# Row turns ahead of head products, a new placement of fillers, and two token tiles on ScalarE, in an attention kernel with a mixture-of-experts layer

**Trace summary.** How to read it: one execution, slowest core, us unless ns; L and a number is a source line. 1 busy time by engine, 2 the same in 40 slices (tenths; PEclk the granted TensorE clock), 3 DMA queues, 4 the chain that set the end, 5 groups by cost and what they waited for, 6 DMA issues and landing times.

```text
span 271.9 us, 4527 instructions; the slowest of 8 cores (269.6 to 271.9 us)
## 1 busy us (share of the span) xinstructions
PE 257.8 (95%) x1509; PEld 205.8 (76%) x1509; DVE 217.9 (80%) x622; ACT 157.3 (58%) x389; POOL 164.7 (61%) x118
## 2 busy tenths in 40 slices
PE   8979799897999999999999999999999999999983
PEld 7767576565676667788888888888888888888972
DVE  4988799799685536767987987987988888889476
ACT  2388597967769765735634644653653663655502
POOL 3497400513502750798597597687878959639982
PEclk9999799999999999999999999999999999999998
DMA  4700000020000201210201202112022003100000
GB/s 126 228 25 2 0 0 4 0 80 0 0 2 0 80 1 62 96 59 18 81 16 61 78 4 77 44 36 77 3 75 80 0 0 108 51 0 0 0 2 19
DMA packets 3480, 10.84 MB, mean 40 GB/s; under 512 B 385, under 2 KB 898, under 8 KB 3330
## 3 DMA queue, kind: packets, MB, share of 16 engines
q1 hardware_dynamic: 3312, 10.49, 12.1%
q10 hardware_dynamic: 146, 0.07, 0.1%
HBM read 10.43 MB, written 0.13 MB: 39 GB/s over the span
## 4 chain that ended last, share of the span: by engine, by line
PE 68%; DVE 15%; POOL 8%; issue 4%; ACT 3%; DMA 1%; POOLq 0%; DVEq 0%; ACTq 0%
PE psum L864 14%; PE psum L866 13%; PE psum L865 13%; PE psum L992 8%; PE psum L1079 5%; DVE max_pad L1267 5%; PE psum L1062 4%; PE psum L883 4%; PE psum L932 2%; POOL p_sum L438 2%; POOL wo_lo L395 2%; POOL part L421 1%; DMA x_all<-in_x 1%; PE psum L849 1%; POOL p_sum L441 1%
## 5 line engine op out<-in xcount | busy, mean ns | idle before, releaser
L622 ACT ACTIVATE prod<-psum,gates 128x128 f32<-128x128 f32 x192 | 54.8, 371 | 50.0 <-PE psum L866 50.0
L1292 DVE SCALAR_TENSOR_TENSOR v_f<-psum,gates,v_f 128x128 f32<-128x128 f32 x256 | 69.6, 342 | 6.0 <-PE psum L866 6.0
L864 PE MATMUL psum<-wv_hi,x_hi 128*128 128x512 f32 x128 | 56.3, 439 | 0.1
L866 PE MATMUL psum<-wv_lo,x_hi 128*128 128x512 f32 x128 | 50.5, 394 | 0.0
L865 PE MATMUL psum<-wv_hi,x_lo 128*128 128x512 f32 x128 | 50.3, 393 | 0.0
L1267 DVE TENSOR_REDUCE max_pad<-psum 128x1 f32<-128x1024 f32 x32 | 38.4, 1217 | 6.8 <-PE psum L883 6.4
L669 ACT ACTIVATE prob<-psum 128x512 f32<-128x512 f32 x64 | 34.7, 603 | 11.7 <-PE psum L1079 11.4
L1290 DVE TENSOR_SCALAR v_f<-psum,gates 128x128 f32<-128x128 f32 x64 | 19.5, 346 | 23.2 <-PE psum L866 22.6
L421 POOL TENSOR_TENSOR part<-prod 128x768 f32<-128x768 f32 x16 | 29.5, 1843 | 10.4 <-ACT prod L622 10.4
L390 POOL TENSOR_TENSOR wv_lo<-raw_v,wv_hi 128x1024 fp32r<-128x1024 f32 x8 | 19.2, 2403 | 23.9 <-ACT wv_hi L585 14.8
L438 POOL TENSOR_TENSOR p_sum<-prob 128x1024 f32<-128x1024 f32 x8 | 19.1, 2382 | 21.3 <-ACT prob L689 15.9
(11 more groups left out here) (167 smaller groups left out, 482.8 us busy)
## 6 DMA issues: line engine op xcount, KB each, us to landing
raw_v<-in_wv SPq DMA_DIRECT2D x8, 512.0 KB, 3.8
raw_o<-in_wo SPq DMA_DIRECT2D x7, 512.0 KB, 3.8
wqk_s<-in_wqk SPq DMA_DIRECT2D x1, 1024.0 KB, 6.5
x_all<-in_x SPq DMA_DIRECT2D x2, 256.0 KB, 3.5
raw_v<-in_wo SPq DMA_DIRECT2D x1, 512.0 KB, 5.7
w_in_s<-in_w_in SPq DMA_DIRECT2D x1, 256.0 KB, 5.0
out<-acc SPq DMA_DIRECT2D x1, 128.0 KB, 1.9
rest_s<-in_rest_in SPq DMA_DIRECT2D x1, 69.0 KB, 1.9
```

Source lines behind the costliest of these rows:

```text
L622: ins = act.activation(prod[:, t, e, :], bank[:, e * P:(e + 1) * P], ACT.Copy, scale=gates[:, col:col + 1])
L864: pe.matmul(bank, l_hi, r_hi, start=True, stop=False)
L866: return pe.matmul(bank, l_hi, r_lo, start=False, stop=True)
L1292: ins = dve.scalar_tensor_tensor(out=outs[side], in0=src, scalar=g, in1=outs[side], op0=ALU.mult, op1=ALU.add)
```

**Starting point.**

| | us |
|---|---|
| time, median of 3 (lowest to highest) | 273.38 (273.22 to 273.74) |
| profiled execution, its own time | 273.72 |
| span of its slowest core | 271.9 |
| TensorE (PE) busy | 257.8 (95%) |
| VectorE (DVE) busy | 217.9 (80%) |
| ScalarE (ACT) busy | 157.3 (58%) |
| GpSimd (POOL) busy | 164.7 (61%) |

**Computes.**

```python
xn = layernorm(x)                                  # x: (2, 1024, 128)
# first layer: 16 heads of width 8, rotary turns on q and k
q, k, v = rotate(xn @ wq.T + bq), rotate(xn @ wk.T + bk), xn @ wv.T + bv
y1 = softmax(q @ k.T / sqrt(8)) @ v  @ wo.T + bo
# second layer: 8 heads of width 128, 8 experts, 2 chosen per token and head
gate_v, gate_o = top2_gates(xn, sel_v_w), top2_gates(xn, sel_o_w)   # sigmoid, top 2, normalised, scaled
q, k = xn @ q_w[h].T, xn @ k_w[h].T
v    = sum_e gate_v[e] * (xn @ v_w[h, e])
ctx  = softmax(q @ k.T / sqrt(128)) @ v
y2   = sum_he gate_o[h, e] * (ctx[h] @ o_w[h, e])
out  = x + y1 + y2
```

**Modification.** Three things are altered. First, of the first four token tiles, VectorE normalises two and ScalarE the other two, as x * rstd + offset, for which VectorE computes the offset. Second, at beats 6, 14 and 22 TensorE turns the next group's maxima into rows ahead of that beat's two head products and no longer behind them. Third, the placement of fillers: gate parts, second-layer items, divisions ("B") and key and query moves get beats listed one by one, the items between the first ten maxima are reordered ("W", ScalarE's spread of two groups' queries, comes three maxima later and the forms "F" one or two), the rounding of the first expert weights moves to other beats, and the rounding of xs_hi moves from before the beats to beat 9, with GpSimd's memset of its first row behind the first weight split.

```diff
+SCALED = (0,)
-EARLY, LATE, GATE_PACE = 17, 20, 1.15
-GATE_SKIP, GATE_AHEAD = 99, 0
+GATE_BEATS = [0, 0, 1, 2, 4, 5, 6, 7, 8, 9, 10, 12, 14]
+XS_BEAT = 9
...
-    before = [maxima[0], ("I", 6), maxima[1], ("W",), maxima[2], ("F", 0), maxima[3], ("F", 1), maxima[4],
-              ("K", 1, 0), maxima[5], ("K", 1, 1), maxima[6], maxima[7], ("rows", 0), maxima[8], ("Q", 0),
-              maxima[9]]
+    before = [maxima[0], ("I", 6), maxima[1], maxima[2], ("F", 0), maxima[3], maxima[4], ("F", 1), maxima[5],
+              ("K", 1, 0), ("W",), maxima[6], ("K", 1, 1), maxima[7], ("rows", 0), maxima[8], ("Q", 0), maxima[9]]
     rest = maxima[per + LEAD:]
     beside = [rest[b:b + 1] for b in range(BEATS)]
-    items = second_layer_order(0)
-
-    early = [item for item in items if item[0] == "A"]
-    for n, item in enumerate(early):
-        beside[EARLY + 2 * n].append(item)
-    late = [item for item in items if item[0] != "A"]
-    left = BEATS - LATE
-    for n, item in enumerate(late):
-        beside[LATE + n * left // len(late)].append(item)
-    for g in range(NG - 1):
-        beside[(g + 1) * NT + 2].insert(0, ("B", g))
-    for b, item in ((0, ("K", 2, 0)), (1, ("K", 2, 1)), (2, ("G", 3)), (5, ("K", 3, 0)), (7, ("Q", 1)), (8, ("K", 3, 1)), (11, ("Q", 2)), (14, ("Q", 3))):
+    for item, b in zip(second_layer_order(0), [20, 17, 21, 23, 19, 20, 25, 26, 22, 26, 29, 25, 29, 27]):
+        beside[b].append(item)
+    for g, b in enumerate([11, 18, 27]):
+        beside[b].insert(0, ("B", g))
+    for b, item in ((0, ("K", 2, 0)), (0, ("K", 2, 1)), (3, ("G", 3)), (7, ("K", 3, 0)), (9, ("Q", 1)), (10, ("K", 3, 1)), (11, ("Q", 2)), (14, ("Q", 3))):
         beside[b].append(item)
...
-ROUNDS = {3: (0, 0), 7: (0, 1), 21: (1, 0), 23: (1, 1)}
+ROUNDS = {2: (0, 0), 10: (0, 1), 20: (1, 0), 25: (1, 1)}
...
+        def scale_tokens(k):
+
+            act.wait_ge(scale_made, SCALED.index(k) + 1)
+            for t in range(k * NT // 2 + 2, (k + 1) * NT // 2):
+                ins = act.activation(xn[:, t, :], x_all[:, t, :], ACT.Identity, scale=rstd[:, t:t + 1], bias=offset[:, t:t + 1])
+            ins.then_inc(scaled, 1)
...
         find_roots(0)
+        scale_tokens(0)
         find_roots(1)
...
-            if item == ("K", 1, 1):
-                round_tokens(1)
...
+            if b == XS_BEAT:
+                round_tokens(1)
...
             pe.wait_ge(xn_made, k + 1)
+            if k in SCALED:
+                pe.wait_ge(scaled, SCALED.index(k) + 1)
...
+            if t == ROWS_BEAT and g < NG - 1:
+                turn_rows(g + 1)
             if b and b % 2 == 0:
                 head_products(b - 2)
                 head_products(b - 1)
-            if t == ROWS_BEAT and g < NG - 1:
-                turn_rows(g + 1)
...
+            if k in SCALED:
+                mean = mv[:, ts, 0:1].rearrange("p t a -> p (t a)")
+                dve.scalar_tensor_tensor(out=offset[:, ts], in0=mean, scalar=-1.0, in1=r, op0=ALU.mult,
+                                         op1=ALU.mult).then_inc(scale_made, 1)
+                tiles = tiles[:2]
...
-            if item[0] == "X" and n > shared + GATE_SKIP:
-                gate_part(part)
-                part += 1
...
-            while part < GATE_PARTS and int((part - GATE_AHEAD) * GATE_PACE) <= b:
+            while part < GATE_PARTS and GATE_BEATS[part] <= b:
```

More of the change, by code:

```diff
@@ L220, in build @@
     cos_s, sin_s = turns_s[:, 0, :, :], turns_s[:, 1, :, :]
+    offset = sb(front, "offset", [P, NT])
     stats, mv = sb(front, "stats", [P, NT, 6]), sb(front, "mv", [P, NT, 2])
@@ L223, in build @@
     front_bytes = 4 * (2 * NT * D + NT * W_IN + NT * P + (NT + NQ) * NH1 * SLOT + 2 * QS + W_IN + 3 * P
-                       + 2 * NT * HD1 + NT * 12 + 2)
+                       + 2 * NT * HD1 + NT * 13 + 2)
     front.close()
@@ L281, in build @@
     ident_made, blanks_made, zeros_made = sem("ident_made"), sem("blanks_made"), sem("zeros_made")
+    scale_made, scaled = sem("scale_made"), sem("scaled")
     var_made, sqrt_made, xn_made = sem("var_made"), sem("sqrt_made"), sem("xn_made")
@@ L384, in _ @@
         pool.memset(xs_lo[0:1, :].bitcast(F32), 0.0).then_inc(x_split, 1)
-        pool.wait_ge(xs_hi_made, 1)
-        pool.memset(xs_hi[0:1, :].bitcast(F32), 1.0).then_inc(ones_put, 1)
         def split_v(h):
@@ L410, in cube @@
             return a.rearrange("p (c e) -> p c e", e=E2)
+        pool.wait_ge(xs_hi_made, 1)
+        pool.memset(xs_hi[0:1, :].bitcast(F32), 1.0).then_inc(ones_put, 1)
         pool.wait_ge(weights_made, 1)
```

**Outcome.** The kernel now needs 1.0% less time.

| | before | after |
|---|---|---|
| time, median, us | 273.31 (273.22 to 273.74) | 270.50 (270.25 to 271.17) |
| ratio | | 0.9899, interval 0.9887 to 0.9912 |
| profiled execution, its own time, us | 273.72 | 270.25 |
| span of its slowest core, us | 271.9 | 268.5 |

A forecast was written before the change was run, and what follows sets the result against it. In the first 100 us the limit alternates: VectorE through the front and key maxima, then TensorE, nearly full except at row turns. Savings of 0.4 + 0.3 + 0.5 = 1.2 us give 272.2 us, range 270.8 to 273.9 us.

The forecast's parts named there:

- the placement of fillers: Gate parts and fillers beside the beats: moving them removes no work, TensorE nearly full behind 70 us; counted zero.
- the front: Up to about 20 us: two normalisations leave VectorE, one small operation comes in; 0.4 us off the path.
- the slow clock: First maxima, 28 to 34 us: matmuls standing later partly fill TensorE's gap; 0.3 us counted, about 1.5 if avoided altogether.
- the row turns: Second and third groups: rows ready one microsecond earlier, products fill TensorE's waits; 0.5 us of 1.9 counted.
- The caution in the prediction: Row turns: the turn itself must now wait for the last maximum, so only 0.5 of 1.9 us is counted.
- The way it could have come out slower: Beats 9 and 10: moves and xs_hi rounding bunched on ScalarE delay exponentials; some 274.2 us, chance of slower 0.19.

The follow-up runs named there:

- the early placement undone: Changed kernel with order between first ten maxima, gate parts, key and query moves, first division, first-head and xs_hi roundings put back: 270.13 us, ratio 0.9890.

**Why the prediction was wrong.**

**The main cause.** The kernel gained 2.8 us, and about 2 us of it comes from the new places of the second layer's first-head items in beats 20 to 30. (A beat is one round of the first layer: scores, exponentials, products.) With these alone, in the kernel before, the time fell from 273.4 to 270.9 us (ratio 0.9900, 0.9881 to 0.9919); with these alone put back, the changed kernel took 272.5 us (ratio 0.9978, 0.9964 to 0.9992). On one core, the stretch from beat 20 to beat 31 took 26.75 us before, 24.70 us after, and 26.76 us again with them put back; the other seven cores differ from these by less than 0.1 us.

**The step that failed.** The prediction counted zero for the placement of fillers (the work put beside the beats by lists), since it "removes no work, and TensorE is nearly full behind 70 us". It placed all of its gain in the front, the slow clock and the row turns instead. Both halves of that reason were true as read and the conclusion was not. In these beats TensorE showed 26.05 us busy of 26.70 us, and afterwards 24.70 of 24.70, with the same 198 matmuls: 1.35 us of waiting lay inside what counted as busy. Four score matmuls that run through in 0.74 us stood as 0.99 us, because the second pair waited for ScalarE to empty its bank. The waits of the weight loads showed it: in that stretch those of the score matmuls had eight waits for ScalarE, 2.6 us together, before (seven of them for exponentials), and three, 1.2 us, after. The term counted as zero was worth about 2 us.

The Trainium skill warns of this measure on its page "Perfetto Trace Analysis", section "Identifying the Most-Contended Engine": matmul busy time does not tell well how near TensorE is to its limit, and the FLOPs done against the peak and the busy share of the weight loads are to be used instead. The trace agrees: TensorE's busy share was 98% before (26.05 of 26.70 us), while the weight loads' share rose from 66% (17.55 of 26.70) to 72% (17.72 of 24.70) with the same work.

**What the placement changed.** Scores, expert tiles and turned rows share three single banks in order, so every filling waits until the third one before it is emptied. From the starts of the matmuls (time to the next start beyond the 15th percentile of its line, an estimate of mine from the traces of cores at the full clock) the 2.0 us fall to three places. In beats 20 to 23, 0.8 us: an expert tile got the bank of the freshly turned rows and had to wait for the copies by ScalarE and VectorE; it now stands ahead of the row turn. In beats 24 to 27, 0.4 us: beat 25 had one expert tile of 0.7 us for TensorE beside exponentials of 1.09 us; a second-layer maximum now stands there as well. In beat 28, 0.8 us: a score bank was that of an expert tile whose four weighings on ScalarE had just begun; the maxima's turn, which had shifted the order, now comes a beat earlier. With the weighing made shorter in the kernel before (one operation for four, with one gate for all four experts, so its result is wrong), the wait at beat 28 shrank from 0.73 to 0.28 us and the time fell 0.2%, but beat 23 waited on for VectorE's copies. So the load of ScalarE explains part of one place; at another it was the order of the banks. The share of each single move was not tried, and the middle place is argued from the trace alone.

**The front, forecast at 0.4 us.** The size was right where it acts: over the eight cores the first maximum's matmul starts at 19.46 us on average in the changed kernel and at 19.90 us with the front alone undone. Whether it reaches the end is open: with the front undone the time was 271.2 us (ratio 0.9926, 0.9901 to 0.9950, against 0.9899, 0.9887 to 0.9912), and on one core the lead was lost again by beat 17.

**The slow clock, forecast at 0.3 us.** The prediction read the gap in TensorE's work at 28 to 30 us as what brings the slow clock, and took the reordered work to fill it in part. The gap only moved: TensorE was busy 1.52 us of 28 to 30 us for 0.73 us before, but 0.90 us of 30 to 32 us for 1.57 us, and the turn of the first rows waits 1.53 us for VectorE's last maximum in both kernels. The slow clock was not avoided: the slowest core showed 0.59 of the full clock in 20 to 24 us, where before it had 0.50 in 32 to 34 us. Half the clock is the 1.2 GHz level. It came as TensorE resumed work after a wait of 1.12 us; core 5 had the same wait there and kept its clock. Four of eight cores had such a stretch after, three before, and in two runs that kept the new order of this work (the second-layer items put back, the row turns put back) one core each fell near 31 us again (0.62 and 0.70 of the full clock in 30 to 32 us). That reading failed.

**The row turns, forecast at 0.5 us.** Turned into rows ahead of the products with the values, the maxima of the second group no longer keep TensorE waiting for 0.77 us, but the turn itself waits 0.69 us for VectorE's last maximum. With the turns put back, a wait of 0.68 us for the copied rows returns in its place and the time is 270.95 us (ratio 0.9913, 0.9890 to 0.9935), not told apart from the change. The caution in the prediction, that the turn must wait for the maximum, was the whole of it there. Of the third group's 1.12 us, only 0.28 us came back with the turns put back, so most of it went by other parts of the change.

**The way it could have come out slower.** The prediction feared that moves bunched on ScalarE at beats 9 and 10 would stall TensorE by about 2 us more than is saved. TensorE did stall there (from 52 to 60 us it was busy 6.08 us on core 5, against 7.75 us with the early placement undone), but ScalarE, busy 5.97 of the 8 us, was not what it waited for. GpSimd's split of the queries now runs beside VectorE's steps of the gate choice; a VectorE addition of 128x80 took 1.75 us there, against 0.24 us with the early placement undone, and TensorE waited for the maximum behind it. Beats 9 to 17 grew by 1.2 us on five cores and by 2.0 us on three, and beats 0 to 9 shrank by 1.2 us, so that the early placement cost nothing by beat 17 on the five and about 0.7 us on the three. Undoing it gave 270.1 us, which the intervals do not tell apart from 270.5 us. That GpSimd's work holds VectorE up is read from these traces; no run moved the split alone.

What stays open: on core 5 the gain is 2.0 us at beat 31 and 2.6 us in the span. The half microsecond behind beat 31, and what part of the change gives it, was not isolated. On the slowest cores, where the spans differ by 3.4 us, 0.9 us lies ahead of beat 20 besides; with the second-layer items put back the rest of the change was worth some 0.2% together, and its parts were not told apart.

**What to carry to other kernels.**

A full TensorE row is no proof that the order of its work is free: take the same set of matmuls between two marks, on a core at the full clock, and compare the elapsed time and the share of the weight loads, not the busy time. Where fillers and the main loop share a ring of banks, each filler's place decides whose emptying the next scores wait for: keep a filler that is slow to empty from coming as many fillings ahead of something urgent as the ring has banks (three here), and give each beat enough TensorE work to cover its exponentials. Turning one transfer ahead of other work helps only if what it waits for is ready: here 0.77 us of one wait became 0.69 us of another. And a gap that closes in one window may stand in the next: follow the wait that makes it, not the window.

**What the runs showed that was not expected.**

The slow clock is not tied to one place: in the profiled runs before and after, seven cores showed one stretch of about 3.4 us at 0.50 of the clock before the last stretch, some near 20 us and some near 31 us, the others none, with the same program. Before, such a core (core 0) began beat 0 about 1.4 us later than core 5 (33.76 and 32.36 us) and was still 1.5 us behind at beat 17 (69.63 and 68.14 us). After, the 1.4 us at beat 0 (33.40 us on core 1 and 32.00 us on core 5) was still there at beat 9 (50.19 and 48.80 us) and had shrunk to 0.6 us at beat 17 (68.69 and 68.10 us), but only because core 5 had the further wait of 0.69 us for VectorE at 58.64 us and core 1 did not.

A short operation of VectorE can stand in a trace at several times its length: the addition of 128x80 took 0.24 us alone and 1.75 us where a GpSimd operation of 2.53 us ran beside it, and it ended about 0.1 us after that one.
